# A vision tower's per-group variance powers, split in two, with a new order on four engines

## The edit

The power is taken twice for each group, over 98x8 numbers: `root_1` directly behind the first norm's sum and `root_2` directly behind the second's. `stat` is split into `variance` and `inv_std`, its memset goes, and each reader waits for the half it needs. `LAG` is 3 in place of 4, and the order of all four engines and of the setup pieces is new. The factor VAR was 1.0 and is dropped.

```diff
--- before.py
+++ after.py
...
@@ -82,57 +81,51 @@
 PAIRED = PAIR_MASK + COLS
 
 SLOTS = len(PIECES) * TILES
-LAG = 4
-VAR = 1.0
-SECOND = 3.0 * VAR
-THIRD, THIRD_REST = 40.0 * VAR ** 3 / 3.0, 80.0 * VAR ** 6
-ROOT_OPS = 1
-MAGIC = float(0x5F3759DF + int(np.log2(VAR) * 2 ** 22) - 2 ** 31)
+LAG = 3
 
 
 
 
 
 STEPS = 72
-SEND_SLOTS = (47, 50)
+SEND_SLOTS = (41, 45)
 
 PE_ORDER = {
     "loop": {
-        "sum_rows": (54, 73), "turn_phat": 100, "apply_a": 103, "scores": 106, "turn_max": 112, "scores_t": 115,
-        "weigh": 122, "turn_context": 130, "turn_u": 134, "apply_g2": 138, "turn_u_four": 160, "turn_uhat": 183,
-        "hidden": (191, 195, 199, 203, 208, 218, 225, 227, 234, 237, 243, 246),
-        "project": (228, 229, 230, 231, 233, 235, 236, 238, 239, 240, 241, 242, 245, 248, 249, 251, 252, 253, 254,
-            257, 258, 260, 261, 262, 264, 265, 268, 269, 272, 273, 276, 277, 279, 281, 288, 291, 292, 293, 294, 295,
-            296, 298),
+        "sum_rows": (40, 64), "turn_phat": 83, "apply_a": 86, "scores": 90, "turn_max": 100, "scores_t": 103,
+        "weigh": 110, "turn_context": 114, "turn_u": 119, "apply_g2": 122, "turn_u_four": 134, "turn_uhat": 146,
+        "hidden": (151, 153, 159, 161, 164, 167, 171, 188, 196, 199, 202, 204),
+        "project": (183, 185, 187, 189, 190, 192, 193, 195, 197, 198, 200, 201, 203, 205, 207, 209, 210, 216, 217,
+            219, 220, 221, 222, 224, 226, 228, 229, 232, 235, 237, 238, 240, 241, 242, 245, 246, 248, 249, 250, 251,
+            252, 253),
     },
 }
 ACT_ORDER = {
     "loop": {
-        "copy_p_tok": 72, "copy_phat": 81, "copy_b": 83, "copy_max": 88, "load_exp": 15, "exponentials": 90,
-        "load_gelu": -492, "copy_context": 93, "copy_u": 97, "copy_u_four": 151, "copy_uhat": 161,
-        "gelu": (163, 164, 166, 167, 170, 217, 219, 220, 222, 224, 229, 230), "take_out": (226, 240, 290, 293),
+        "copy_p_tok": 72, "copy_phat": 75, "copy_b": 77, "copy_max": 83, "load_exp": 82, "exponentials": 86,
+        "load_gelu": 8, "copy_context": 88, "copy_u": 90, "copy_u_four": 98, "copy_uhat": 145,
+        "gelu": (146, 148, 150, 151, 153, 159, 161, 163, 165, 166, 167, 169), "take_out": (168, 228, 229, 236),
     },
 }
 POOL_ORDER = {
-    "inverse_roots": 3,
     "loop": {
-        "scale_p": 76, "scale_u": 151, "p_into_u": 82, "split_u": 144,
-        "low_part": (157, 158, 159, 160, 217, 218, 221, 222, 224, 225, 227, 228),
+        "root_1": 73, "root_2": 88, "scale_p": 74, "scale_u": 89, "p_into_u": 80, "split_u": 86,
+        "low_part": (150, 151, 153, 154, 155, 156, 157, 159, 216, 219, 220, 221),
     },
 }
 DVE_ORDER = {
     "loop": {
-        "reduce": (0, 3, 4, 5, 6, 7, 10, 11, 12, 13, 14, 16), "maxima": (80, 81), "context": 87, "norm1": 73,
-        "norm2": 146,
+        "reduce": (0, 2, 3, 4, 5, 8, 9, 10, 11, 13, 15, 16), "maxima": (78, 79), "context": 84, "norm1": 73,
+        "norm2": 86,
     },
 }
 
-PE_SETUP = {"basis": (0, 0), "coef": (0, 1), "gram": (0, 2), "w1": (0, 71), "w0t": (0, 71), "resid": (1, 31),
-            "f": ((1, 34), (1, 43), (1, 43), (1, 58), (1, 58), (1, 62))}
-ACT_SETUP = {"coef": (0, 0), "basis": (0, 1), "w1": (1, 8), "w0t": (1, 8), "f": (1, 25)}
-DVE_SETUP = {"gram": (0, 0), "scores": (0, 7), "basis": (0, 7), "g2": (0, 13),
-             "biases": (0, 16), "resid": (1, 10), "f": (1, 17)}
-POOL_SETUP = {"wproj": (0, 0), "w1": (1, 10), "w0t": (1, 10)}
+PE_SETUP = {"basis": (0, 0), "coef": (0, 1), "gram": (0, 2), "w1": (0, 71), "w0t": (0, 71), "resid": (1, 14),
+            "f": ((1, 18), (1, 31), (1, 31), (1, 42), (1, 42), (1, 47))}
+ACT_SETUP = {"coef": (0, 0), "basis": (0, 1), "w1": (1, 2), "w0t": (1, 2), "f": (1, 18)}
+DVE_SETUP = {"gram": (0, 0), "scores": (0, 8), "basis": (0, 8), "g2": (0, 13),
+             "biases": (0, 16), "resid": (1, 8), "f": (1, 14)}
+POOL_SETUP = {"wproj": (0, 0), "w1": (1, 8), "w0t": (1, 8)}
 
 
 def constants():
...
@@ -218,8 +211,9 @@
         uhat_tok = sb("uhat_tok", [HALF, 2, GROUP, BASIS])
         uhat_four = sb("uhat_four", [HALF, 2, GROUP, 4, Q])
         prod = sb("prod", [HALF, 2, 2, GROUP, BASIS + 1])
-        stat = sb("stat", [HALF, 2, 2, 2 * GROUP])
-        minus_half = sb("minus_half", [HALF, 2, 2 * GROUP])
+        variance = sb("variance", [HALF, 2, 2 * GROUP])
+        inv_std = sb("inv_std", [HALF, 2, 2 * GROUP])
+        minus_half = sb("minus_half", [HALF, 2 * GROUP])
         phat_rows = sb("phat_rows", [128, TOKENS])
         b_rows = sb("b_rows", [128, TOKENS])
         probs_t = sb("probs_t", [HALF, GROUP, 2, TOKENS])
...
@@ -418,9 +413,9 @@
             def norm1(m):
 
                 if first(m):
-                    dve.wait_ge(setup_pool_self, 10)
-                    dve.memset(prod[:, 0, :, :, CHANNELS], VAR * EPS)
-                    dve.memset(prod[:, 1, :, :, BASIS], VAR * EPS)
+                    dve.wait_ge(setup_pool_self, 9)
+                    dve.memset(prod[:, 0, :, :, CHANNELS], EPS)
+                    dve.memset(prod[:, 1, :, :, BASIS], EPS)
                 dve.wait_ge(p_tok_ready, m + 1)
                 gram = ps[0:HALF, 0, 0:4 * COLS].rearrange("p (h g b r) -> p h g b r", h=2, g=2, b=GROUP)
                 dve.tensor_tensor(prod[:, 0, :, :, 0:CHANNELS], p_tok[:], gram[:, :, 1],
@@ -428,8 +423,8 @@
                 dve.wait_ge(norm1_multiplied, m + 1)
                 if not first(m):
 
-                    dve.wait_ge(root_steps, ROOT_OPS * m)
-                dve.tensor_reduce(stat[:, 0, 0, :], prod[:, 0, :, :, 0:CHANNELS + 1].rearrange("p h b r -> p (h b) r"),
+                    dve.wait_ge(inv1_ready, m)
+                dve.tensor_reduce(variance[:, 0], prod[:, 0, :, :, 0:CHANNELS + 1].rearrange("p h b r -> p (h b) r"),
                                   AX.X, ALU.add).then_inc(norm1_summed, 1)
 
             def norm2(m):
@@ -438,9 +433,10 @@
                 dve.tensor_tensor(prod[:, 1, :, :, 0:BASIS], u_tok[:, :, :, 0:BASIS], gram2[:, :, :, 0:BASIS],
                                   ALU.mult).then_inc(norm2_multiplied, 1)
                 dve.wait_ge(norm2_multiplied, m + 1)
-
-                dve.wait_ge(root_steps, ROOT_OPS * (m + 1))
-                dve.tensor_reduce(stat[:, 0, 1, :], prod[:, 1].rearrange("p h b r -> p (h b) r"),
+                if not first(m):
+
+                    dve.wait_ge(inv2_ready, m)
+                dve.tensor_reduce(variance[:, 1], prod[:, 1].rearrange("p h b r -> p (h b) r"),
                                   AX.X, ALU.add).then_inc(norm2_summed, 1)
 
             def maxima(m, pair):
@@ -720,6 +716,7 @@
                 if not first(m):
 
                     pe.wait_ge(u_stack_ready, m)
+                    pe.wait_ge(norm2_multiplied, m)
                 if first(m):
                     pe.wait_ge(setup_dve, DVE_G2)
                 for h in range(2):
...
@@ -1087,38 +1083,43 @@
                 pool.wait_ge(setup_act, ACT_W1)
                 pool.tensor_tensor(w1_lo[:], w1_f32, w1_hi[:].bitcast(F32), ALU.subtract).then_inc(setup_pool, 1)
 
-            inv_std = stat[:, 1].rearrange("p k (h b) -> p k h b", h=2)
-
-            def inverse_roots(n, on):
-
-                at = ROOT_OPS * (n - 1)
-                if 1 in on:
-                    pool.wait_ge(norm1_summed, n)
-                if 2 in on:
-                    pool.wait_ge(norm2_summed, n - 1)
-                var, y = stat[:, 0], stat[:, 1]
-                pool.tensor_tensor(y, var, minus_half[:], ALU.pow).then_inc(root_steps, 1)
-                pool.wait_ge(root_steps, n)
+            def inverse(part, h):
+                rows = inv_std[:, part, GROUP * h:GROUP * (h + 1)]
+                return rows.unsqueeze(2).broadcast_to([HALF, GROUP, (CHANNELS, BASIS)[part]])
+
+            def root_1(m):
+                pool.wait_ge(norm1_summed, m + 1)
+                if not first(m):
+
+                    pool.wait_ge(phat_tok_ready, 3 * m)
+                pool.tensor_tensor(inv_std[:, 0], variance[:, 0], minus_half[:], ALU.pow).then_inc(inv1_ready, 1)
+
+            def root_2(m):
+                pool.wait_ge(norm2_summed, m + 1)
+                if not first(m):
+
+                    pool.wait_ge(uhat_scaled, 2 * m)
+                pool.tensor_tensor(inv_std[:, 1], variance[:, 1], minus_half[:], ALU.pow).then_inc(inv2_ready, 1)
 
             def scale_p(m):
 
+                pool.wait_ge(inv1_ready, m + 1)
                 if not first(m):
 
                     pool.wait_ge(context_summed, m)
                 for h in range(2):
                     pool.tensor_tensor(phat_tok[:, h, :, 0:CHANNELS], p_tok[:, h],
-                                       inv_std[:, 0, h, :].unsqueeze(2).broadcast_to([HALF, GROUP, CHANNELS]),
-                                       ALU.mult).then_inc(phat_tok_ready, 1)
+                                       inverse(0, h), ALU.mult).then_inc(phat_tok_ready, 1)
                 pool.memset(phat_tok[:, :, :, MAX_P:MAX_P + 1], 0.0).then_inc(phat_tok_ready, 1)
 
             def scale_u(m):
 
```

(25 more changed lines are left out.)

## What the kernel has to compute

```python
# x: 64 images, 12 channels, 224 x 224; patches of 16 x 16 make 196 tokens
pooled = x.reshape(Bb, Cc, n, K, n, K).sum(axis=(3, 5))
h = einsum('bcij,ce->bije', pooled, channel_weights).reshape(Bb, n * n, 192)
h = h + attention(layernorm(h), W_qkv, b_qkv)     # one head, softmax(q k / sqrt(192)) v
h = h + ffn(layernorm(h), w_fc, b_fc, w_proj, b_proj, alpha_e, alpha_r)
# ffn: hidden 768, tanh-GELU, weights scaled by coefficient masks
# layernorm: (x - mean) / sqrt(var + 1e-5), no weights
```

## Baseline

| | |
|---|---|
| median of 3 runs | 480.42 us (479.36 to 480.55) |
| profiled execution, its own time | 479.64 us |
| its span in the profile | 477.9 us |
| PE busy | 423.2 us (89%) |
| DVE busy | 386.3 us (81%) |
| POOL busy | 341.9 us (72%) |
| ACT busy | 310.8 us (65%) |
| mean granted TensorE clock | 0.95 |

### One profiled run, no edit

How to read it: one execution, slowest core, us unless ns; L and a number is a source line. 1 busy time by engine, 2 the same in 40 slices (tenths; PEclk the granted TensorE clock), 3 DMA queues, 4 the chain that set the end, 5 groups by cost and what they waited for, 6 DMA issues and landing times.

```text
span 477.9 us, 10024 instructions
## 1 busy us (share of the span) xinstructions
PE 423.2 (89%) x3794; PEld 370.2 (77%) x3794; DVE 386.3 (81%) x343; ACT 310.8 (65%) x765; POOL 341.9 (72%) x450
## 2 busy tenths in 40 slices
PE   2996693779999999999999989898999799998897
PEld 2735442468989898989898979797988788897897
DVE  3766798999999999999999999989998999811000
ACT  1011222568787879697978786876787687869581
POOL 2011715197979797979797969695888869796991
PEclk9999556599999999999999999998999999999999
DMA  7999999999999999999999999999999999400011
GB/s 243 357 378 405 406 406 406 405 405 406 404 409 405 411 406 410 402 409 408 408 409 410 408 408 409 407 408 408 411 405 411 406 412 408 164 24 29 24 52 52
DMA packets 54026, 166.72 MB, mean 349 GB/s; under 512 B 6031, under 2 KB 6812, under 8 KB 53978
## 3 DMA queue, kind: packets, MB, share of 16 engines
q1 hardware_dynamic: 53978, 166.08, 88.8%
HBM read 156.42 MB, written 9.63 MB: 348 GB/s over the span
## 4 chain that ended last, share of the span: by engine, by line
DVE 46%; PE 20%; DMA 18%; POOL 6%; issue 5%; ACT 2%; SPq 2%; DVEq 0%; POOLq 0%
DVE pooled L415 40%; DMA xs<-x 18%; PE ps L571 18%; DVE phat_tok L449 4%; POOL h_lo L1148 2%; POOL stat L1100 2%; SPq L356 1%; ACT probs_t L954 1%; DVE prod L438 1%; DVE prod L426 0%; POOL u_four L1142 0%; POOL u_four L1138 0%; PE ps L652 0%; PE ps L691 0%; PE ps L797 0%
## 5 line engine op out<-in xcount | busy, mean ns | idle before, releaser
L415 DVE TENSOR_REDUCE pooled<-xs 128x28 f32<-128x1792 f32 x192 | 331.6, 1778 | 16.4 <-DMA xs<-x 16.2
L1148 POOL TENSOR_TENSOR h_lo<-h_f,h_hi 128x448 fp32r<-128x448 f32 (+1 forms) x192 | 192.9, 1030 | 65.8 <-ACT h_hi L1004 65.6
L571 PE MATMUL ps<-w_hi,h_hi 128*112 128x192 f32 x672 | 183.1, 272 | 0.4 <-POOL h_lo L1148 0.4
L571 PE MATMUL ps<-w_hi,h_lo 128*112 128x192 f32 x672 | 176.3, 262 | 0.0
L571 PE MATMUL ps<-w_lo,h_hi 128*112 128x192 f32 x672 | 175.9, 262 | 0.0
L571 PEld LDWEIGHTS ps<-w_hi,h_hi 128*112 128x112 f32 x672 | 119.8, 178 | 9.2 <-issue 7.7
L571 PEld LDWEIGHTS ps<-w_lo,h_hi 128*112 128x112 f32 x672 | 119.8, 178 | 1.7
L1003 ACT ACTIVATE h_f<-ps 128x448 f32<-128x448 f32 (+1 forms) x192 | 98.2, 511 | 35.1 <-PE ps L571 34.1
L571 PEld LDWEIGHTS ps<-w_hi,h_lo 128*112 128x112 f32 x672 | 120.4, 179 | 0.0
L1004 ACT ACTIVATE h_hi<-ps 128x448 fp32r<-128x448 f32 (+1 forms) x192 | 98.4, 512 | 0.0
L571 PE MATMUL ps<-uhat_stack,f_stack 128*128 128x448 f32 (+1 forms) x192 | 76.4, 399 | 1.4 <-ACT h_hi L1004 1.4
(11 more groups left out here) (140 smaller groups left out, 529.2 us busy)
## 6 DMA issues: line engine op xcount, KB each, us to landing
xs<-x SPq DMA_DIRECT2D x336, 448.0 KB, 13.0
out<-out_sb SPq DMA_DIRECT2D x16, 336.0 KB, 13.6
out<-out_sb SPq DMA_DIRECT2D x16, 252.0 KB, 13.1
out_sb<-wfc SPq DMA_DIRECT2D x1, 576.0 KB
wproj_sb<-wproj SPq DMA_DIRECT2D x1, 576.0 KB
wqkv_sb<-wqkv SPq DMA_DIRECT2D x1, 432.0 KB
cf<-const_full SPq DMA_DIRECT2D x1, 400.5 KB, 3.2
h_f<-const_paired SPq DMA_DIRECT2D x1, 153.0 KB, 3.7
```

The lines of the kernel that those rows point to most:

```text
L415: dve.tensor_reduce(pooled[n % 2][:, t, GRID * low:GRID * high].rearrange("p (i j) -> p i j", j=GRID), rows, AX.XY, ALU.add).then_inc(redu ...
L571: return pe.matmul(o, a, b, start=start, stop=stop)
L1148: pool.tensor_tensor(h_lo[:, t, columns[part]], h_f32[:, unit % 4, 0:width[part]], h_hi[:, t, columns[part]].bitcast(F32), ALU.subtract).t ...
```

## Forecast, written ahead of the run

Transfers were taken to bound the loop and TensorE's backlog the end, whose 64.4 us would become an estimated 54 us: 480.4 - 10.4 = 470.0 us, between 462 and 480, with chances 0.76 faster, 0.06 same, 0.18 slower.

## Timing with the edit

Change in run time: -1.6%.

The new kernel takes 471.94 us, the median of four runs (471.57 to 473.07), beside 480.21 us for the kernel before, now also over four runs; the ratio is 0.984, with a 95% interval of 0.983 to 0.986, so 1.6% less and clear of the noise. The profiled execution's span fell from 477.9 to 469.8 us, by 8.1 us.

What follows compares the result with a forecast made beforehand.

Steps and rivals of the forecast that it cites:

- goes into the start: Start of the kernel: the work moved ahead goes there, where the transfers run anyway; no size of its own.
- the steps of TensorE's order behind the last row sum: End of the kernel: 225 steps in 64.4 us, 0.286 us each, become 189 steps, an estimated 54 us.
- it would land when it did: Loop's end: the last slice of `x`, summed at 413.5 us before, should land at the same time as before.
- The end is set by the backlog on TensorE: Last 64.4 us of the span: groups loaded but not projected set the end, TensorE busy 21.3 of 24 us.
- 1.5 us to spare in each group: Loop, near the end: transfers bound it; VectorE, busy 94.1 of 100 us, has about 1.5 us spare per 26 us group.
- The other side: VectorE's waits before the maxima grow 2.5 us a group, overrunning the spare time by 1 us, 16 times: 486 us; slower 0.18.
- One 98x8 power: GpSimd: one 98x16 power of 2.92 us becomes two 98x8 powers of 1.5 us each, so GpSimd's sum stays.
- the shorter power would give back 1.4 us of the loop: VectorE's path from first norm to maxima and second norm: the shorter power gives back about 1.4 us, making 486 us less likely.

## Afterwards

### Why the prediction was right, and which of its steps were not

The forecast was 470.0 us, 10 us faster; it came to 471.94 us, 8.3 us faster. The place of the gain was foreseen; part of the reason for it, and the room in the loop, were not.

**The main cause.** The gain lies in the last group's way. From its first norm to TensorE's turn (transposition) of its normed `u` it took 34.35 us in the old order and 24.93 us in the new one, because the order puts less of the older groups' work ahead of it: 230 matmuls in place of 316 on TensorE, and 21.4 us of work in place of 30.1 on GpSimd, with 12 low parts (the subtractions that split hidden values in two) in place of 16. The largest pieces are 3.8 us between the two norms and 2.7 us less waiting of the second power for GpSimd's other work; of the 3.0 us behind that power's start, 1.3 are the shorter power itself. The work moved away was not saved. 86 more matmuls run before the last group's first norm, in time that TensorE had idle there (68 of them by 120 us, so the prediction's "goes into the start" held), and that event came at 417.18 us beside 416.83.

**The size.** The prediction counted the steps of TensorE's order behind the last row sum, 189 in place of 225, and took the time to go with them: 54 us in place of 64.4. Measured from the end of the last slice sum, which is at 414.9 us before (one sum later than the event I had taken, 413.5) and at 416.0 us after, 63.0 us became 53.8. The shortening was 9.1 us and not 10.4, and the last slice was ready 1.0 us later, where the prediction said it would land when it did. That later end is the loop's own pace and not the transfers': with all loads after the first group left out, the new kernel still ended its last slice sum at 415.7 us.

**"The end is set by the backlog on TensorE" was half of it.** With 84 of the older groups' matmuls left out behind the last slice, the kernel before still took 479.87 us, and the new one, with about 69 of them gone there, 471.21 us. With the low parts of two older groups cut short instead, the kernel before took 477.95 and the new kernel 470.21 us. TensorE and GpSimd bind the last group's way to within about 2 us of each other. The new order takes older work from both at once, in about the same proportion (27% of the matmuls, 29% of GpSimd's busy time), and that is why the step count came near the truth; the prediction had not looked at GpSimd there, so this was luck. That the way gets shorter only when both engines have less ahead of them fits all four of these runs; a run with work of both left out was not made. Counting one engine's backlog would have been wrong for a change that lightens one engine only.

**"1.5 us to spare in each group" was mis-sized.** The prediction took VectorE to have this slack because it was busy for 94.1 of 100 us near the end of the loop, where a group's transfers take 25 us and VectorE needs 23.6 us itself. (The wait of 13.5 us that it named there was a transfer's own time; VectorE waited for `x` 7.2 us in all behind 250 us.) But VectorE starts behind the transfers and has to catch up first; the kernel before did so only after some 250 us. The new order's group takes 24.3 us on a closed cycle through GpSimd, TensorE and ScalarE, 0.7 us more than the old one, and meets the transfers only at the last group. So the spare time was about 0.7 us a group, and the change used it all. With all loads after the first group left out, the old order took 471.35 us and the new one 472.18 us. The new order is not faster as such; it trades 0.7 us a group, hidden behind the transfers, for 9.4 us in the last group's way.

The transfers run at 404 to 413 GB/s in the middle of the new kernel's span. The Trainium skill, "Perfetto Trace Analysis", section "Roofline", says that a core alone is bounded by its 16 DMA engines at about 435 GB/s together; the trace agrees in that the mean busy share of the 16 engines is full (1.02 to 1.03) while the rate stands a little below that figure.

**The other side was misread and underpriced.** The prediction saw the risk in VectorE's waits ahead of the maxima, 11.6 us of idle time, which might grow by 2.5 us a group, of which 1 us would be paid: 486 us. But 11.3 of those 11.6 us are two waits, in the first group and in the last, behind all slice sums; between 110 us and the last group VectorE doesn't wait there in either kernel. The loop grew on another path, the cycle through the powers, and there added time has a higher price: with the first power taken twice, 1.65 us more a group, the kernel took 514.46 us, and a group 2.94 us more. TensorE then idled for 1.74 us in each group, from 162 us on its granted clock fell to 0.50 behind that, and the matmuls there took 4.84 us in place of 3.52. The Trainium skill, "TensorE: Matmul & The Clock Gate", part 1, says that the array's clock is gated by how busy it has lately been, with half rate as the lower of two states; the trace agrees, with 0.50 granted between 218 and 220 us of that run.

**The power.** One 98x8 power was taken to cost 1.5 us and took 1.65. Splitting it in the old order gave 2 us (478.63 beside 480.58 us), and the new order with one power for both variances took 599.46 us: the split is what allows the order, and the order brings most of the gain. That the shorter power would give back 1.4 us of the loop was wrong: the loop became 0.7 us longer. In the old order the chain of waits ran through VectorE's slice sums from 110 us on, so a shorter power had nothing to give back there; in the new one two powers stand on the cycle, 3.3 us together.

### What to carry to other kernels

Cut the span at events of the last unit of work and count what runs between them on every engine: that showed where the 8 us were, while the busy shares of the whole span rose by 1 to 3 points and say nothing. The chain of waits gives an order of events, not a price: the powers held 45 us of the chain, making them nearly free brought at most 1.9 us, and making one of them twice as long cost 42.5. In a pipeline at the balance of transfers and compute, measure the loop without its loads before spending its slack.

### What the runs showed that I had not expected

With the first power taken twice, TensorE idled for 1.74 us in each group, and behind that gap the granted clock was halved for some 3 us in every group from 162 us on: 1.65 us of added work on another engine became 2.94 us a group. In the group before that, the same gap left the clock at 1.00 and the price was 1.64 us. The kernel before has two such stretches of its own (0.50 from 330 to 332 us, behind a gap of 1.60 us, and 0.55 from 380 to 382 us, behind one of 2.42 us), and the new one has none between 100 and 460 us. Work left out of TensorE's last stretch gave nothing back either, and the granted clock was lower there (0.94 in place of 1.00 behind the last turn); how much of the loss is the clock's was not measured.

GpSimd's power took 2.92 us for 16 columns and 1.65 us for 8; if it goes straight with the columns, these two sizes give an estimated 0.16 us a column and 0.4 us for the call, while a product of the same 98x8 shape takes 0.20 us.

A switch of ScalarE's function table costs 1.28 us and stands twice in each group's cycle, 2.6 of 24.3 us; in the new kernel the next instruction starts 0.01 us behind the load:

```profile
426.36 1.28 ACT L985 ACT_TABLE_LOAD   x1
427.65 0.20 ACT L985 ACTIVATE warmed<-zero 128x1 f32<-128x1 f32 x1
```
